# Writing out the loops of a two-layer transformer kernel

**Trace summary.** One profiled execution on the slowest core, in us unless ns is written; L12 is line 12 of the kernel. 1 busy time (PEld: TensorE's weight loads), 2 busy tenths in 40 slices (PEclk: granted clock), 3 DMA queues, 4 the chain that ended last, 5 costly groups with the idle time before them and its releaser, 6 DMA issues. The chain is left out here.

```text
span 3572.5 us, 100226 instructions
## 1 busy us (share of the span) xinstructions
PE 3113.9 (87%) x39684; PEld 2005.0 (56%) x39684; DVE 2524.8 (71%) x3465; ACT 2023.5 (57%) x3078; POOL 2442.1 (68%) x1621
## 2 busy tenths in 40 slices
PE   5988998958998988898899898889559999999899
PEld 2444444447766766676676676667334444444387
DVE  3776667747786777677677677777447777777677
ACT  2555555536665666566565566666226666666533
POOL 3444444459998898899799899888227777777600
PEclk8999999979999999999999999999869999999999
DMA  1000000023222222322222222222000000000001
GB/s 41 6 5 7 5 5 5 5 64 83 61 67 76 64 58 67 87 61 66 77 61 65 78 66 57 67 68 61 25 3 4 3 3 3 3 3 3 7 18 29
DMA packets 87061, 137.48 MB, mean 38 GB/s; under 512 B 19761, under 2 KB 33969, under 8 KB 85809
## 3 DMA queue, kind: packets, MB, share of 16 engines
q1 hardware_dynamic: 86704, 132.31, 13.8%
HBM read 30.53 MB, written 1.05 MB: 9 GB/s over the span
## 5 line engine op out<-in xcount | busy, mean ns | idle before, releaser
L1267 POOL TENSOR_TENSOR b_t<-b_t 128x1024 f32<-128x1024 f32 x192 | 456.0, 2375 | 171.3 <-DVE b_t L1120 169.1
L1279 POOL TENSOR_TENSOR b_rn<-b_ss,minus_half 128x16 f32<-128x16 f32 x192 | 561.7, 2925 | 6.1
L486 POOL TENSOR_TENSOR a_prob<-a_prob,a_scale 128x1024 f32<-128x1024 f32 (+1 forms) x192 | 278.2, 1466 | 408.4 <-DVE a_scale L537 207.4
L1284 POOL TENSOR_TENSOR b_hat<-b_t,b_rn 128x1024 f32<-128x1024 f32 x192 | 365.3, 1902 | 8.4
L1715 ACT ACTIVATE c_prob<-c_psS 128x2048 f32<-128x2048 f32 x128 | 240.4, 1878 | 215.4 <-DVE c_pairs L1825 135.0
L437 ACT ACTIVATE a_prob<-a_psS,a_nmax 128x512 f32<-128x512 f32 (+3 forms) x384 | 219.3, 579 | 119.7 <-DVE a_nmax L511 119.7
L1755 POOL TENSOR_TENSOR c_acc<-c_acc,c_pairs 128x1024 f32<-128x1024 f32 x96 | 228.1, 2377 | 82.9 <-DVE c_pairs L1825 82.9
L793 PE MATMUL b_psC<-ident,b_hat 128*128 128x128 f32 x1536 | 239.4, 286 | 38.6 <-ACT b_hid L1022 16.5
L1596 PE MATMUL c_psS<-c_Q,c_K 64*128 64x512 f32 x1032 | 259.5, 621 | 3.8 <-ACT c_prob L1715 3.6
L1607 PE MATMUL c_psO<-c_prob,c_V 128*64 128x512 f32 x1024 | 246.3, 601 | 13.5 <-DVE c_heads L1814 13.5
L511 DVE TENSOR_REDUCE a_nmax<-a_psS 128x2 f32<-128x1024 f32 (+1 forms) x193 | 183.3, 950 | 99.6 <-PE a_psS L312 77.7
(11 more groups left out here) (242 smaller groups left out, 7871.8 us busy)
## 6 DMA issues: line engine op xcount, KB each, us to landing
b_win<-b_v SPq DMA_DIRECT2D x576, 128.0 KB
b_win<-b_v SPq DMA_DIRECT2D x384, 64.0 KB
b_w_raw<-in_b_wqkv SPq DMA_DIRECT2D x6, 1536.0 KB, 7.1
b_wo<-in_b_wo SPq DMA_DIRECT2D x6, 512.0 KB, 3.5
e_w_gu<-in_e_gate_up SPq DMA_DIRECT2D x18, 128.0 KB, 2.1
b_w<-in_b_w SPq DMA_DIRECT2D x6, 341.0 KB, 3.2
a_wb<-in_a_wqkv SPq DMA_DIRECT2D x9, 192.0 KB, 2.4
a_wa<-in_a_wqkv SPq DMA_DIRECT2D x9, 192.0 KB, 2.4
```

Source lines behind the costliest of these rows:

```text
L486: nc.gpsimd.tensor_tensor(prob[:, i % 4, :, c * CH:c * CH + n], prob[:, i % 4, :, c * CH:c * CH + n], spread(scale[:, i % 2, c, :], 2, n), ...
L1267: nc.gpsimd.tensor_tensor(t1[:, x, :], t1[:, x, :], t2[:, x, :], ALU.add).then_inc(pchain, 1)
L1279: nc.gpsimd.tensor_tensor(rn[:, x, :], ss[:, x, :], m.minus_half[:, 0:H], ALU.pow).then_inc(pchain, 1)
L1284: nc.gpsimd.tensor_tensor(hat[:, u, 1 - x, :].rearrange("p (hp e f) -> p e hp f", e=2, f=DH), t1[:, x, :].rearrange("p (e hp f) -> p e hp ...
```

**Old kernel.**

- median of 3 runs: 3581.77 us (3581.05 to 3584.75)
- the profiled execution, its time / its span: 3574.24 us / 3572.5 us
- TensorE busy: 3113.9 us (87%), 39684 matmuls
- VectorE, ScalarE, GpSimd busy: 2524.8, 2023.5, 2442.1 us
- transfers of instructions: 275 packets with 4.51 MB, 82 with 0.66 MB
- TensorE busy from 20 to 700 us (causal attention): 597.30 of 680 us
- TensorE, GpSimd busy from 2050 to 2150 us (windowed layers): 90.44, 91.58 of 100 us
- TensorE busy from 2750 to 3250 us (capped attention): 482.52 of 500 us
- TensorE busy from 3380 to 3560 us (experts): 164.80 of 180 us

**Reference program.**

```python
x = L0_attn_x
xn = _layernorm(x, axis=-1)
x = x + _L0_attn_ref(xn, ...) + _L0_ffn_ref(xn, ...)   # causal attention; six windowed layers
xn = _layernorm(x, axis=-1)
x = x + _L1_attn_ref(xn, ...) + _L1_ffn_ref(xn, ...)   # capped attention; experts
return x
```

```python
for i in range(DEPTH):
    x = attn_layer(shift_tokens(x), Wqkv[i], q_scale[i], k_scale[i], Wo[i]) + x
    x = ffn_layer(shift_tokens(x), ln_g[i], ln_b[i], W1[i], b1[i], W2[i], b2[i]) + x
```

**Modification.** Every `with engine.Fori(a, b) as g:` becomes `for g in range(a, b):`, on all engines and in all four looped stages, 20 loops in all. The counter is then a number of the program that builds the code, so each iteration has its own instructions, and waits, slices and addresses are constants. Nothing else is edited.

```diff
@@ causal_attention (sync, tensor, scalar, gpsimd, vector alike)
-            with pe.Fori(0, PAIRS) as g:
+            for g in range(0, PAIRS):
                 for i in range(UNITS):
...
@@ windowed_layers (sync, tensor, scalar, vector, gpsimd alike)
-            with pe.Fori(0, LAYERS - 1) as layer:
+            for layer in range(0, LAYERS - 1):
                 for n in range(4, 20):
                     slot("body", layer, n)
...
@@ experts (sync, tensor, scalar, gpsimd, vector alike)
-            with act.Fori(0, NE // 2 - 1) as i:
+            for i in range(0, NE // 2 - 1):
                 two_experts(i, False)
             two_experts(NE // 2 - 1, True)
```

More of the change, by code:

```diff
@@ L284, in _ @@
             sp.dma_start(wo[:, :], d["a_wo"][0]).then_inc(wo_in, 16)
-            with sp.Fori(0, PAIRS) as g:
+            for g in range(0, PAIRS):
                 sp.wait_ge(pm_ps, use(g, 0))
@@ L453, in _ @@
             values_out(START + 4, 0, 0)
-            with act.Fori(0, PAIRS) as g:
+            for g in range(0, PAIRS):
                 for i in range(UNITS):
@@ L487, in normalise @@
                                         spread(scale[:, i % 2, c, :], 2, n), ALU.mult).then_inc(norm_done, 1)
-            with pool.Fori(0, PAIRS) as g:
+            for g in range(0, PAIRS):
                 for i in range(UNITS):
@@ L542, in _ @@
             maximum(0, 0, 0)
-            with dve.Fori(0, PAIRS) as g:
+            for g in range(0, PAIRS):
                 for i in range(UNITS):
@@ L738, in _ @@
                 windows(0, n)
-            with sp.Fori(0, LAYERS - 1) as layer:
+            for layer in range(0, LAYERS - 1):
                 sp.wait_ge(w_split, START + 3 * layer + 3)
@@ L1087, in _ @@
                 slot("first", 0, n, ffn=False)
-            with act.Fori(0, LAYERS - 1) as layer:
+            for layer in range(0, LAYERS - 1):
                 for n in range(4, 20):
@@ L1249, in _ @@
                 slot("first", 0, n, ffn=False)
-            with dve.Fori(0, LAYERS - 1) as layer:
+            for layer in range(0, LAYERS - 1):
                 for n in range(4, 20):
@@ L1344, in _ @@
                 slot("first", 0, n, ffn=False, shifted=False)
-            with pool.Fori(0, LAYERS - 1) as layer:
+            for layer in range(0, LAYERS - 1):
                 for n in range(4, 20):
@@ L1925, in _ @@
             load(0, 1)
-            with sp.Fori(1, NE // 2) as i:
+            for i in range(1, NE // 2):
                 for u in range(2):
@@ L1958, in down @@
                 last.then_inc(y_ps, 1)
-            with pe.Fori(0, NE // 2) as i:
+            for i in range(0, NE // 2):
                 for c in range(PER):
@@ L1997, in lower_weights @@
                     .then_inc(w_split, 1)
-            with pool.Fori(0, NE // 2) as i:
+            for i in range(0, NE // 2):
                 for u in range(2):
@@ L2019, in _ @@
                 v.tensor_tensor(x_lo[:, tokens], m.xnT[:, tokens], x_hi[:, tokens], ALU.subtract).then_inc(x_split, 1)
-            with dve.Fori(0, NE // 2) as i:
+            for i in range(0, NE // 2):
                 dve.wait_ge(y_done, START + PER * i)
```

**Forecast.** The prediction asked where back edges or register waits delay work, and found only the windowed layers' four back edges: 25.4 us, less a little made good later, about 24 us. So 3581.8 - 24 = 3558 us, range 3543 to 3576 us.

**Effect.** Faster: a run takes 1.7% less time than it did.

| | before | after |
|---|---|---|
| median of 6 runs | 3581.41 us (3573.25 to 3584.75) | 3515.76 us (3512.45 to 3526.91) |
| span of the profiled execution | 3572.5 us | 3512.8 us |

The ratio is 0.9826, 95% interval 0.9809 to 0.9843: faster by 65.6 us at the medians.

The account below looks back on a forecast made before the run.

Parts of the forecast that it names:

- The loops of the other stages cost nothing.: Causal attention, capped attention over pairs and experts: back edges delay no work now, so nothing was counted for them.
- A back edge of the layers costs 6.36 us, four 25.4 us.: Windowed layers: GpSimd's normalised queries 22.74 us apart behind a back edge, 16.38 us in the written-out last layer.
- A little may be made good later, so 24 us.: Windowed layers: part of the 25.4 us may be recovered later in a layer, leaving about 24 us gain.
- Waits on constants bring nothing, so the rest of a layer stays as it is.: Windowed layers: constant waits alone give no visible gain; four written-out tail tiles take 73.2 us, four loop-body tiles 71.6 us.
- The strongest way to the other side: stalls in the small matmuls grow by half.: TensorE, layers: straight code lengthens issue stalls by half, some 42 us more, about 3600 us; 0.07 for slower.

**Why the prediction was wrong.**

The forecast took 24 us off for the four back edges of the windowed layers (a back edge is the jump from the end of a loop's pass to its top) and nothing for the rest. 65.6 us came. The main cause is the delivery of code to TensorE in the windowed layers. The trace shows it as waits on "issue" that end behind the landing of a packet of 256 instructions: 109.7 us before, 64.5 us after, with TensorE's stretches at half clock down from 61 to 17 us. Writing out the layers' loops alone gave 55 us (3526.65 beside 3581.91 us). With every loop kept and TensorE's code merely moved by 112 instructions it was 37 us (3546.09 beside 3583.28 us).

- *The loops of the other stages cost nothing.* This held for the causal attention and the experts, and nearly for the capped attention. From its first scale copy to its last, six kernels with the loop took 706.7 to 708.5 us and two without it 703.0 and 703.6 us: 3 to 5 us that the forecast left out. In the causal attention 4 packets of the first instruction queue came in over the first 720 us before and 28 after: TensorE's loop there ran without being fetched again.
- *A back edge of the layers costs 6.36 us, four 25.4 us.* The number came out. It was read from the interval between two of GpSimd's normalised queries behind a back edge; the four such intervals fell from 90.1 to 64.6 us, by 25.6 us. But it isn't a fixed price of the loop. With all loops kept and TensorE's code moved by 112 instructions the same four intervals fell to 74.0 us, so 16.1 of the 25.6 us came off with the back edges still there, and that the number came out so closely is in part luck. A cleaner measure of the size is a pair of kernels in which TensorE runs the same instructions, with its own layer loop written out in both and the other four engines' in one: 3552.52 and 3526.65 us, 26 us apart.
- *A little may be made good later, so 24 us.* This failed: nothing was made good. By the times of VectorE's maxima the lead over the kernel before grew by 54.6 us over the layers. The four tiles behind the back edges gave 9.1, 9.5, 7.4 and 5.8 us, 31.7 us in all, and the tiles between them 23 us more.
- *Waits on constants bring nothing, so the rest of a layer stays as it is.* This is the step that failed most. The first half stands: with the loops of the four other engines written out, and their waits on constants, the kernel took 3583.97 us beside 3581.91 us. But the second half put the stalls inside the layers at nothing, on a comparison that doesn't carry it. Four tiles of the written-out tail had been read as 73.2 us and four of the loop's body as 71.6 us. By VectorE's maxima, groups of four tiles without a back edge take 69.9 to 76.1 us in the body, by their place in the layer, so the two readings say little; and both stretches had their own borders of code packets. In the loop the same unlucky set of borders came back in every pass. Besides the back edges the stalls were 95.1 us before and 64.5 us after. With all loops kept, moving TensorE's code by 112 instructions took 37 us off, moving it by 176 took 10 us off (3573.27 us). Even the tail, written out in both kernels, gained 4.7 us from tile 4 of the last layer to its end (single tiles scatter by some 3 us).
- *The strongest way to the other side: stalls in the small matmuls grow by half.* The place was the right one to look at and the direction was wrong. They shrank by a third.

Which engine's loop counted: TensorE's alone written out took 3552.52 us (31 us less), the other four alone 3583.97 us (nothing), all five 3526.65 us (55 us less). The parts don't add. By the traces all engines wait at a back edge at about the same time, and the longest wait sets the restart. With TensorE's gone, ScalarE's of 4.2 to 4.7 us took its place, at one back edge VectorE's. That is why the others' loops are worth nothing alone and about 26 us behind TensorE's.

How much of the gain is back edges and how much is inner borders isn't settled sharply. The 26 us between the two kernels with the same TensorE program can't come from TensorE's borders; in the slower one ScalarE waits 18.0 us on issue at the four back edges. With TensorE's code moved by 112 instructions in both, loops kept and loops written out are 26 us apart as well (3546.09 and 3520.01 us), though their inner borders differ. That leaves some 40 us for the place of the borders, about what the shift with all loops kept gave. The tiles divide it otherwise: 31.7 us came up behind the back edges, but 23.1 us came up in the same tiles with all loops kept and the code moved, and borders within these tiles and the half clock are in both figures. The 45 us by which the stalls fell and the 44 us less at half clock are different times: of the 61 us at half clock before, 1.3 us lay within a stall. At half clock at most half the time is lost, so these 44 us are worth at most 22 us, an estimate from the traces' clock records. That the borders' places alone can move the kernel by tens of microseconds is shown; the share of each in this change is what is left when the other is taken off, not a measurement by itself.

**What to carry to other kernels.**

A wait on "issue" is a quantity with a place: look where it sits in the engine's instruction stream, for the loop here repeated its unlucky places in every pass, and the written-out program spread them. Before writing out a loop, see whether its code is fetched again each time round (the instruction queue's packets in that stretch, and the gap at its back edge): the small loops here that weren't gave 5 us at most, the long one on the engine that set the pace gave most of the gain. Write out all engines that meet at the back edge, or the next one's wait takes over; and when two stretches are compared to price a change, make sure that they don't differ in something that the change moves.

**What was not expected of the hardware.**

At about one border between code packets in five TensorE stood for 0.4 to 2.2 us, mostly within a run of 128 small matmuls, and 112 harmless instructions ahead of a stage, in time that TensorE spent waiting anyway, made the kernel 37 us faster. In all eight traces TensorE went on from these stalls 1.0 to 1.7 us after the packet had landed and 2.1 to 3.3 us after its transfer had begun. Stretches at half clock often follow such waits, but not in proportion. From the first to the last residual of the layers, TensorE had 61 us at half clock with 110 us of waits before, and 17 us with 65 us after. With the layer loops of the other engines written out and TensorE's kept it had 85 us with 113 us of waits, and was no slower than before. With the loops written out and the code moved by 112 instructions it had 31 us with 62 us of waits.
